# A four-layer graph network: row-statistics, K/Q split and residual addition of the last layer on GpSimd, and the third layer's second product in plain float32

## The diff under test

In the last layer, ScalarE now evacuates K and Q as they are into `lo_s`, and GpSimd makes the high part from it and subtracts in place; the bank is free after ScalarE's copy. The storing queue waits for GpSimd's split. The scaling of a pair of row blocks is one VectorE instruction instead of two, the addition of the input goes to GpSimd, and of the row statistics only the first step (`bn_stats`) stays on VectorE: GpSimd joins the two halves of each row's statistics with small tensor operations. In the third layer, the second product takes the rectified rows and the weights in float32, without the split; ScalarE only rectifies, and VectorE evacuates the product with its bias added, which ScalarE did. The split of the second weights is gone too.

```diff
+
+
+class RowNormPool:
...
+    def vector(self, nc, dve, y, n, slot):
+
+        for t in range(self.width):
+            nc.vector.bn_stats(self.stats[:, slot, t, :], y[:, t, :]).then_inc(self.stats_done, 1)
...
+    def pool(self, nc, pool, y, out, n, slot):
+
+        w, own = self.width, 5 + 9 * n
+        shape = [P, w, C]
+        mean, var = self.mv[:, slot, :, 0], self.mv[:, slot, :, 1]
+        half_and_count = self.consts[:, 0:2, :].rearrange("p k w -> p w k")
+        diff, rstd = self.diff[:, slot, :], self.rstd[:, slot, :]
+        pool.wait_ge(self.stats_done, (n + 1) * w)
+        pool.sem_inc(self.passed, 1)
+        nc.gpsimd.tensor_tensor(self.sums[:, slot], self.stats[:, slot, :, 1:3], self.stats[:, slot, :, 4:6], ALU.add).then_inc(self.own, 1)
+        nc.gpsimd.tensor_tensor(diff, self.stats[:, slot, :, 1], self.stats[:, slot, :, 4], ALU.subtract).then_inc(self.own, 1)
+        pool.wait_ge(self.own, own + 1)
+        pool.sem_inc(self.passed, 1)
+        nc.gpsimd.tensor_tensor(self.mv[:, slot], self.sums[:, slot], half_and_count, ALU.mult).then_inc(self.own, 1)
+        pool.wait_ge(self.own, own + 2)
+        pool.sem_inc(self.passed, 1)
+        nc.gpsimd.tensor_tensor(diff, diff, diff, ALU.mult).then_inc(self.own, 1)
+        pool.wait_ge(self.own, own + 3)
+        pool.sem_inc(self.passed, 1)
+        nc.gpsimd.tensor_tensor(y, y, mean[:, :, None].broadcast_to(shape), ALU.subtract).then_inc(self.own, 1)
+        pool.wait_ge(self.own, own + 4)
+        pool.sem_inc(self.passed, 1)
+        nc.gpsimd.tensor_tensor(diff, diff, self.consts[:, 2, :], ALU.mult).then_inc(self.own, 1)
+        nc.gpsimd.tensor_tensor(rstd, var, self.consts[:, 3, :], ALU.add).then_inc(self.own, 1)
+        pool.wait_ge(self.own, own + 7)
+        pool.sem_inc(self.passed, 1)
+        nc.gpsimd.tensor_tensor(diff, diff, rstd, ALU.add).then_inc(self.own, 1)
+        pool.wait_ge(self.own, own + 8)
+        pool.sem_inc(self.passed, 1)
+        nc.gpsimd.tensor_tensor(rstd, diff, self.consts[:, 4, :], ALU.pow).then_inc(self.own, 1)
+        pool.wait_ge(self.own, own + 9)
+        pool.sem_inc(self.passed, 1)
+        nc.gpsimd.tensor_tensor(out, y, rstd[:, :, None].broadcast_to(shape), ALU.mult).then_inc(self.normed, 1)
...
                                      accum_out=cols[:, mt:mt + 1]).then_inc(s["ev_done"], 1)
             act.wait_ge(s["w_ps"], 1)
-            nc.scalar.copy(wt_f[:], pw[:]).then_inc(s["wt_done"], 1)
+            nc.scalar.copy(wt_f[:], pw[:, 0:H]).then_inc(s["wt_done"], 1)
+            nc.scalar.copy(l2.w2[:], pw[:, H:2 * H]).then_inc(s["wt_done"], 1)
 
...
-            split_weights(nc, dve, ((wt_f[:, 0:H], l2.w1_hi[:], l2.w1_lo[:]), (wt_f[:, H:2 * H], l2.w2_hi[:], l2.w2_lo[:])), s["w_split"])
+            split_weights(nc, dve, ((wt_f[:], l2.w1_hi[:], l2.w1_lo[:]),), s["w_split"])
+            dve.wait_ge(s["wt_done"], 2)
 
 
...
@@ -1109,14 +1177,12 @@
         t2 = norm_tiles(Mem(nc, ctx, "l2p"), 1)
         stats2 = m.sb("stats2", [P, NB * HALVES * 6])
         r_f = m.sb("r_f", [P, 2, KH, N])
-        r_hi, r_lo = m.sb("r_hi", [P, 2, KH, N], F32R), m.sb("r_lo", [P, 2, KH, N], F32R)
         z = r_f[:, :, 0, :]
         y = r_f[:, :, 1, :].rearrange("p g (t c) -> p g t c", c=C)
         norm = RowNormScalar(m, NT)
...
@@ -1145,12 +1211,13 @@
         def _(pe):
             def product(at):
                 b, par = at(0)
+                if not isinstance(b, int) or b >= 2:
+                    pe.wait_ge(s["o_done"], b - 1)
                 for n in range(HALVES):
                     for k in range(KH):
-                        pe.wait_ge(s["r_lo"], b * KH + k + 1)
-                        for i, (w, v) in enumerate(((l2.w2_hi, r_hi), (l2.w2_hi, r_lo), (l2.w2_lo, r_hi))):
-                            last = nc.tensor.matmul(ps[par][:, n, :], w[:, k * P:(k + 1) * P], v[:, par, k, n * BANK:(n + 1) * BANK],
-                                                    start=k == 0 and i == 0, stop=k == KH - 1 and i == 2)
+                        pe.wait_ge(s["r_done"], b * KH + k + 1)
+                        last = nc.tensor.matmul(ps[par][:, n, :], l2.w2[:, k * P:(k + 1) * P], r_f[:, par, k, n * BANK:(n + 1) * BANK],
+                                                start=k == 0, stop=k == KH - 1)
                 last.then_inc(s["o_ps"], 1)
 
             def turn(at):
@@ -1172,18 +1239,9 @@
                 for k in range(KH):
                     nc.scalar.activation(r_f[:, par, k, :], l2.hT[:, k, bass.ds(b * N, N)], ACT.Relu,
                                          bias=t1["shift"][:, k:k + 1], scale=t1["scale"][:, k:k + 1]).then_inc(s["r_done"], 1)
-                act.wait_ge(s["r_done"], (b + 1) * KH)
-                nc.scalar.copy(r_hi[:, par, 1], r_f[:, par, 1]).then_inc(s["r_hi1"], 1)
 
             def first(at):
-                if ahead := at(1):
-                    rectify(*ahead)
-                if now := at(0):
-                    b, par = now
-                    act.wait_ge(s["o_ps"], b + 1)
-                    act.sem_inc(s["passed"], 1)
-                    nc.scalar.activation(oT[:, bass.ds(b * N, N)], flat(ps[par]), ACT.Identity,
-                                         bias=l2.p2[:, 0:1]).then_inc(s["o_done"], 1)
+                rectify(*at(0))
 
             def second(at):
                 if now := at(0):
@@ -1208,23 +1266,15 @@
                 batch_norm_terms(nc, dve, l2.stats[:, k, :], l2.p1[:, 1, k:k + 1], l2.p1[:, 2, k:k + 1], t1,
                                  (s["own1"], s["var1"], s["rstd1"]), k, s["bn1"])
 
-            def split(b, par):
-                for k in range(KH):
-                    if k == 0:
-                        dve.wait_ge(s["r_done"], b * KH + 1)
-                        nc.vector.tensor_copy(r_hi[:, par, k], r_f[:, par, k]).then_inc(s["r_hi0"], 1)
-                    dve.wait_ge(s[f"r_hi{k}"], b + 1)
-                    nc.vector.tensor_tensor(r_lo[:, par, k], r_f[:, par, k], as_f32(r_hi[:, par, k]), ALU.subtract).then_inc(s["r_lo"], 1)
-
             def first(at):
-                if ahead := at(1):
-                    split(*ahead)
-                if now := at(0):
-                    b, par = now
-                    dve.wait_ge(s["o_done"], b + 1)
-                    for n in range(HALVES):
-                        nc.vector.bn_stats(stats2[:, bass.ds((b * HALVES + n) * 6, 6)],
-                                           oT[:, bass.ds(b * N + n * BANK, BANK)]).then_inc(s["stats"], 1)
+                b, par = at(0)
+                dve.wait_ge(s["o_ps"], b + 1)
+                dve.sem_inc(s["passed"], 1)
+                nc.vector.tensor_scalar(oT[:, bass.ds(b * N, N)], flat(ps[par]), l2.p2[:, 0:1], None, ALU.add).then_inc(s["o_done"], 1)
+                dve.wait_ge(s["o_done"], b + 1)
+                for n in range(HALVES):
+                    nc.vector.bn_stats(stats2[:, bass.ds((b * HALVES + n) * 6, 6)],
+                                       oT[:, bass.ds(b * N + n * BANK, BANK)]).then_inc(s["stats"], 1)
 
             def second(at):
                 b, par = at(0)
@@ -1235,7 +1285,7 @@
                 dve.wait_ge(s["y_done"], b + 1)
                 norm.vector(nc, dve, y[:, par], b, par)
 
-            over_graphs(dve, 1, 0, first)
+            over_graphs(dve, 0, 0, first)
             dve.wait_ge(s["stats"], NB * HALVES)
             batch_norm_terms(nc, dve, stats2[:], l2.p2[:, 1:2], l2.p2[:, 2:3], t2, (s["own2"], s["var2"], s["rstd2"]), 0, s["bn2"])
             over_graphs(dve, 0, 0, second)
...
         y = m.sb("y", [P, 2, 2, C])
-        norm = RowNorm(m, 2)
+        norm = RowNormPool(m, 2)
         pS = [m.ps(f"pS{k}", [P, HALVES, BANK]) for k in range(2)]
...
-                done(sp, "x_left", b * NP + ORDER.index((K, 1)) + 1)
+                sp.wait_ge(s["split_done"], (b - 1) * 4 + 2)
                 for g in range(4):
                     for h in range(NH):
                         load_k(sp, par, g, h, (hi_s, lo_s)[g % 2], s["k_in"])
...
                 if st == 22 and (later := at(st + STEPS)):
-                    done(sp, "x_left", later[0] * NP + ORDER.index((Q, 1)) + 1)
-                    sp.sem_inc(s["sp_passed"], 1)
+                    sp.wait_ge(s["split_done"], (later[0] - 1) * 4 + 4)
+                    sp.sem_inc(s["passed"], 1)
                     done(sp, "s_ps", (later[0] - 1) * STEPS + STEPS // 2)
...
 
+            def split(b, par, kind, n):
+
+                part, use = slice(n * BANK, (n + 1) * BANK), (b - 1) * 4 + 2 * (kind == Q) + n
+                done(pool, "x_left", b * NP + ORDER.index((kind, n)) + 1)
+                pool.sem_inc(s["pool_passed"], 1)
+                nc.gpsimd.tensor_copy(hi_s[:, part], as_f32(lo_s[:, part])).then_inc(s["high_done"], 1)
+                pool.wait_ge(s["high_done"], use + 1)
+                pool.sem_inc(s["pool_passed"], 1)
```

(83 more changed lines are left out.)

## The computation

```python
def _layernorm(x, axis=-1, eps=1e-05):
    m = jnp.mean(x, axis=axis, keepdims=True)
    v = jnp.var(x, axis=axis, keepdims=True)
    return (x - m) / jnp.sqrt(v + eps)
...
def _L2_gnn_ref(features, A, W1, b1, g1, be1, W2, b2, g2, be2):
    ...
    h = jax.nn.relu(_batchnorm(x @ W1.T + b1, g1, be1))      # 8192 rows, 256 hidden
    out = h @ W2.T + b2                                      # the second product, 128 out
    out = _batchnorm(out, g2, be2)
    return out.reshape(b, n, -1)

def _L3_gnn_ref(h, W, adj):
    B, N, IN_DIM, OUT_DIM, H = (2, 2048, 128, 128, 4)
    HEAD_DIM = OUT_DIM // H
    ...
    qkv = h @ W
    qkv = qkv.reshape(Bn, Nn, 3, H, HEAD_DIM).transpose(2, 0, 3, 1, 4)
    q, k, v = (qkv[0], qkv[1], qkv[2])
    mask = jnp.where(adj == 0, -jnp.inf, 0.0)
    scores = jnp.einsum('bhid,bhjd->bhij', q, k) / np.sqrt(HEAD_DIM) + mask
    attn = jax.nn.softmax(scores, axis=-1)
    out = jnp.einsum('bhij,bhjd->bhid', attn, v)
    return out.transpose(0, 2, 1, 3).reshape(Bn, Nn, OUT_DIM)
x = _layernorm(x + _L0_gnn_ref(x, adj, ...), axis=-1)
x = _layernorm(x + _L1_gnn_ref(x, adj, adj, ...), axis=-1)
x = _layernorm(x + _L2_gnn_ref(x, adj, ...), axis=-1)
x = _layernorm(x + _L3_gnn_ref(x, L3_gnn_W, adj), axis=-1)
```

## Baseline

| | |
|---|---|
| measured time, median of 3 | 1547.32 us (1546.93 to 1550.23) |
| the profiled execution: its time, its span | 1547.39 us, 1545.6 us |
| busy over the span: TensorE, VectorE, ScalarE, GpSimd | 92%, 68%, 60%, 17% |
| busy from 1057 to 1129 us (a 72 us stretch of the last layer): TensorE, VectorE, ScalarE, GpSimd | 71.78, 64.32, 65.04, 10.35 us |
| the same from 1129 to 1201 us | 68.58, 60.98, 61.37, 8.27 us |
| TensorE's granted clock from 830 to 870 us, and from 1057 to 1489 us | 0.87, 1.00 of full speed |

### Its profile

One profiled execution on the slowest core, in us unless ns is written; L12 is line 12 of the kernel. 1 busy time (PEld: TensorE's weight loads), 2 busy tenths in 40 slices (PEclk: granted clock), 3 DMA queues, 4 the chain that ended last, 5 costly groups with the idle time before them and its releaser, 6 DMA issues. The chain is left out here.

```text
span 1545.6 us, 28123 instructions
## 1 busy us (share of the span) xinstructions
PE 1415.1 (92%) x9396; PEld 1106.4 (72%) x9396; DVE 1052.1 (68%) x2145; ACT 926.6 (60%) x1682; POOL 267.7 (17%) x406
## 2 busy tenths in 40 slices
PE   5999999979999999999499653899999999999997
PEld 3788888858888888888388432666666666666665
DVE  5988888933341242331477774789888898889897
ACT  3666666642141142321423766789888998889896
POOL 1244434310010010100360013011111111111112
PEclk9999999999999999999799875899999999999999
DMA  7000000000000000000000000342332223231310
GB/s 221 1 1 1 0 0 0 0 25 1 1 0 0 0 0 0 0 0 0 13 1 1 0 0 19 91 92 61 81 71 64 63 66 73 53 84 41 89 39 15
DMA packets 39940, 48.98 MB, mean 32 GB/s; under 512 B 8480, under 2 KB 26272, under 8 KB 39840
## 3 DMA queue, kind: packets, MB, share of 16 engines
q1 hardware_dynamic: 39456, 46.89, 12.4%
q10 hardware_dynamic: 384, 0.79, 0.2%
HBM read 9.90 MB, written 4.19 MB: 9 GB/s over the span
## 5 line engine op out<-in xcount | busy, mean ns | idle before, releaser
L1576 DVE CUSTOM_DVE_ANT_0 l_e_s<-l_pS,keep_neg_a 128x1024 f32<-128x1024 f32 x256 | 311.8, 1218 | 30.2 <-PE l_pS L1455 24.5
L1524 ACT ACTIVATE l_e_s<-l_e_s,l_rmin 128x1024 f32<-128x1024 f32 x256 | 296.5, 1158 | 16.2 <-DVE l_rmin L1576 15.7
L1438 PEld LDWEIGHTS l_pE<-keep_ident,l_e_s 128*128 128x128 f32 x2048 | 221.3, 141 | 97.5 <-issue 83.0
L1438 PE MATMUL l_pE<-keep_ident,l_e_s 128*128 128x128 f32 x2048 | 279.5, 279 | 7.8 <-issue 2.3
L679 PE MATMUL l_ps<-graph_a2t,l_n_hi 128*128 128x512 f32 x512 | 201.0, 393 | 4.8 <-DVE l_n_lo L802 4.8
L679 PE MATMUL l_ps<-graph_a2t,l_n_lo 128*128 128x512 f32 x512 | 200.2, 391 | 0.0
L1455 PE MATMUL l_pS<-l_k,l_q 128*128 128x512 f32 x512 | 192.3, 457 | 8.0 <-DMA l_q<-l_lo_s 8.0
L1532 ACT COPY l_et<-l_pE 128x512 f32<-128x512 f32 x256 | 148.8, 581 | 32.5 <-PE l_pE L1438 30.3
L1585 DVE COPY l_et<-l_pE 128x512 f32<-128x512 f32 x192 | 132.0, 688 | 16.0 <-PE l_pE L1438 15.2
L1469 PE MATMUL l_pV<-l_et,l_v_n 128*32 128x256 f32 x2048 | 136.4, 385 | 0.0
L140 POOL TENSOR_TENSOR l_ln_ve<-l_ln_mv,l_ln_consts 128x2 f32<-128x2 f32 x64 | 12.8, 200 | 675.0 <-DVE l_ln_mv L127 675.0
(11 more groups left out here) (225 smaller groups left out, 2581.4 us busy)
## 6 DMA issues: line engine op xcount, KB each, us to landing
l_q<-l_hi_s SPq DMA_DIRECT2D x128, 64.0 KB, 2.0
l_q<-l_lo_s SPq DMA_DIRECT2D x124, 64.0 KB, 2.0
l_k<-l_hi_s SPq DMA_DIRECT2D x56, 128.0 KB, 2.4
l_k<-l_lo_s SPq DMA_DIRECT2D x56, 128.0 KB, 2.4
keep_x_all<-in_x SPq DMA_DIRECT2D x8, 512.0 KB, 7.0
l_a_f<-in_adj SPq DMA_DIRECT2D x8, 512.0 KB, 10.4
out_x<-l_y SPq DMA_DIRECT2D x32, 128.0 KB, 1.8
l_k<-l_k SPq DMA_DIRECT2D x12, 128.0 KB, 2.8
```

The lines of the kernel that those rows point to most:

```text
L1438: last = nc.tensor.transpose(pE[k][:, j * P:(j + 1) * P], e_s[:, st % 4, (4 * k + j) * P:(4 * k + j + 1) * P], keep.ident[:])
L1524: nc.scalar.activation(e_s[:, st % 4, :], e_s[:, st % 4, :], ACT.Exp, bias=rmin[:, st:st + 1], scale=-1.0, accum_out=rsum[:, st // 8, st % ...
L1576: nc.vector.tensor_tensor_reduce(out=e_s[:, st % 4, :], in0=pS[st % 2][:].rearrange("p a b -> p (a b)"), in1=keep.neg_a[:, 2 * ib + i2, :] ...
```

## On the chip

The edit cost 2.6% of the run time.

The changed kernel took 1588.86 us (median of 4, 1587.1 to 1592.15) against 1548.78 us for the kernel before in the same comparison: a ratio of 1.0261, with a 95% interval of 1.0238 to 1.0285. It is 40 us slower. The profiled execution's span grew by 44.8 us, from 1545.6 to 1590.4 us; the changed kernel's profiled execution took 1592.15 us, the longest of its four, so this is more than the 40 us between the medians.

What follows compares the result with a forecast made beforehand. TensorE was taken to bound the last layer, and after the change the third layer's second product alone. Terms 7 + 2 + 0.5 + 3 - 1 = 11.5 us less, rounded down to 10.5, gave 1537 us, between 1532 and 1543.5.

Steps and rivals of the forecast that it cites:

- GpSimd's split starts the K loads about 1 us later: Last layer: GpSimd's two operations, with a subtraction of 512 columns, start the K loads about 1 us later.
- ScalarE waits about that much longer: Last layer: ScalarE, already waiting 1.7 us per graph for the K loads before writing Q, waits about 1 us longer.
- the layer still 3 us shorter: Last layer as a whole, with the later K loads counted against the gains: 3 us less.
- The gain set against it: Last layer: TensorE's waits for VectorE's low parts, 5.8 us over six graphs, should go because ScalarE's copy frees the bank.
- The gain in the third layer: Third layer: second product 7 us less, bound by TensorE alone; first product's wait for cast and subtraction gone, 2 us less.
- The half microsecond for the weights' split: Third layer: dropping the split of the second weights saves 0.5 us.
- TensorE is the bound in the last layer, so relieving VectorE buys little: Last layer: TensorE busy 71.78 of 72 us, VectorE and ScalarE with about 7 us to spare, so relieving VectorE gains little.
- The longer chain at the end costs 1 us: End of the program: the longer chain there adds 1 us.
- The other side: Last layer: late exponentials idle TensorE 2 us per graph, GpSimd slows VectorE: 14 us more, 1551 us; chance of slower 0.06.

## Review

### Why the prediction was wrong

**The main cause.** The forecast was 1537 us, and the kernel took 1588.9 us. The change put GpSimd's split of K (and of Q) ahead of its normalisation of a finished pair of row blocks. The store of that pair waits for the normalisation, and it stands ahead of the 16 K loads (and the next store ahead of the 16 loads of Q's first half) in the same queue. So both sets of loads start about 4 us later (4.3 us for K, 3.6 us for Q): the K loads 7.3 us instead of 3.0 us after ScalarE begins to evacuate K's second half, the Q loads about 7.5 instead of 3.9 us. With nothing changed but the store put behind the loads, the kernel took 1535.1 us. With the last layer of the kernel before and seven small extra loads ahead of the K loads and seven ahead of the Q loads, which hold them up by as much, it took 1590.5 us. The first removes the loss with all of GpSimd's work in place, the second makes it without any of GpSimd's new work.

**How the lateness becomes time.** The chain of a graph is: K's low part, 16 issues of about 0.63 us each (10.1 us in all at the fastest; in five of six graphs of the changed kernel an issue among the last four took longer, and it was 10.4 to 11.8 us), the last load landing, then ScalarE writes Q. In the kernel before ScalarE already waited 1.7 us per graph for that chain; there was no slack for 4 us more. ScalarE now waits 6.6 us per graph, and TensorE stands. The queue's order in the changed kernel, from 1140 to 1172 us:

```profile
1153.62 0.37 SPq L1411 DMA_DIRECT2D out_x<-l_y  x1
1154.14 2.44 SPq L1374 DMA_DIRECT2D l_k<-l_hi_s  x4
...
1161.71 3.67 SPq L1374 DMA_DIRECT2D l_k<-l_lo_s  x4
```

ScalarE and TensorE at the end of that chain, in the changed kernel (two views, ScalarE from 1143 to 1175 us, TensorE from 1160 to 1175 us):

```profile
1167.25 0.60 ACT L1586 ACTIVATE l_lo_s<-l_p_prep 128x512 f32<-128x512 f32 x1 [6.77 <-DMA l_k<-l_lo_s]
```

```profile
1167.90 2.08 PE L1500 MATMUL l_p_prep<-l_xT,keep_w_qkv 128*128 128x512 f32 x2 [4.43 <-ACT l_lo_s L1586]
```

The Trainium skill says the same of where such a wait sits ("DMA: Bandwidth & Descriptors", section "Anatomy of one DMA — SWDGE (gpsimd) path", told there beside DMAs that GpSimd issues, where here SyncE issues them): the DMA engines do not wait on semaphores, "any semaphore wait happens on the issuing sequencer before dispatch". The trace agrees: K's low part was ready at 1149.68 us, and the queue issued nothing until 1153.62 us, when the store's wait was over.

**"GpSimd's split starts the K loads about 1 us later": the step that failed.** The prediction compared the durations of two ways to split, and that comparison was fair: 0.61 + 1.28 us on GpSimd against 0.69 us on VectorE. With the store out of the way the loads even start 2.87 us after the evacuation begins, where the kernel before has 3.03: there VectorE's split was over after 1.33 us, and the loads waited 1.7 us longer for the store. GpSimd's split is over after 2.84 us, still ahead of the 3.03 us, so by these numbers the slower split alone would not have made the loads late. What was left out is that the loads don't wait for the split alone. Both streams are in order: GpSimd's, where the normalisation now follows the split, and the storing queue's, where the store precedes the loads. The split (2.1 us from the start of its cast to its end) and a normalisation that grew from 2.3 to 3.75 us now come one after the other; before, they ran side by side on two engines. The lateness was 4.3 us and not 1 us.

**"ScalarE waits about that much longer", with the layer still 3 us shorter: also missed.** ScalarE waited 4.9 us per graph longer, and TensorE's idle time in the last layer grew by 37.3 us, from 26.0 to 63.3 us. The Q loads were not considered at all, and with the K loads on time they still cost half of the loss: with the store behind the K loads only, the kernel took 1561.4 us, between 1588.9 (neither) and 1535.1 us (both). Nor was one microsecond as cheap as forecast: with the split put back on VectorE the K and Q loads are 1.2 us late, and the last layer took 596.8 us, where it took 589.1 us with the last layer as before and 586.1 us with the store behind the loads. The gain set against it was smaller than the prediction had it, too. Its 5.8 us of TensorE's waits for VectorE's low parts add up waits of matmuls and of weight loads: 2.2 and 1.5 us are the same three waits, the other 2.1 us are of weight loads while the matmuls went on, so TensorE stood for 1.5 us. With the store behind the loads these waits are gone, as forecast.

**The clock.** The prediction counted no cost of it in the last layer. TensorE's matmuls are the same 4,928, and they took 15.0 us longer in all. Four stretches of the changed kernel across one such gap (length, busy us of TensorE, its weight loads, VectorE, ScalarE, GpSimd, granted clock, DMA share, GB/s):

```profile
1148.00:1163.00 15.00, 15.00 (x138) 9.85 (x137) 13.58 (x26) 11.83 (x23) 5.37 (x13) 1.00 0.51 115
1163.00:1168.00 5.00, 0.57 (x6) 0.34 (x4) 0.30 (x2) 0.75 (x2) 0.00 (x0) 0.93 0.48 106
1168.00:1172.00 4.00, 4.00 (x17) 2.67 (x17) 0.95 (x1) 3.92 (x8) 2.93 (x4) 0.66 0.00 0
1172.00:1178.00 6.00, 6.00 (x58) 4.61 (x60) 4.13 (x9) 4.76 (x10) 3.98 (x11) 1.00 0.01 2
```

TensorE was fully busy at 2.4 GHz, then had 0.57 us of work in 5 us, and after that the granted clock was 0.66 for 4 us, so that part of them ran at 1.2 GHz. Then it was back. Behind the wait for the Q loads, which ended at 1190.23 us, it was 0.65 from 1190 to 1194 us. The Trainium skill calls the low level the default state, which activity releases ("TensorE: Matmul & The Clock Gate", section "What's actually happening"); that the clock falls behind the gap and comes back with work is what these rows show. These gaps are paid twice, as idle time and as slow matmuls behind them. Not every gap is: in the kernel before TensorE stood for 2.30 us ahead of 1185.70 us, and the granted clock stayed at 1.00 around it.

**The gain in the third layer: right.** The forecast for this part was 9.5 us. The second product was forecast to take 7 us less and to start 2 us sooner after the first rectification. Its starts span 29.3 us instead of 36.3 us, and it starts 1.3 us after the first rectification (864.7 to 866.0 us) instead of 3.3 us (862.95 to 866.2 us). The half microsecond for the weights' split is not to be seen: the stage began 1.7 us later in this trace (864.66 against 862.95 us), and why is not settled; in the traces of the kernels that share this part it began between 863.5 and 865.1 us. Alone, this part of the change took the kernel to 1537.5 us, 11.9 us less than the kernel before (9.9 to 15.2), while its trace shows everything ahead of the last layer 7.9 us shorter; another 2.2 us lie in the last layer, whose code is unchanged, and their cause is open.

**"TensorE is the bound in the last layer, so relieving VectorE buys little": it fits, but the size is not shown.** With the store behind the loads the last layer takes 586.1 us with the relief (VectorE busy for 464.0 us); with the last layer as before it takes 589.1 us (502.0 us). That is 3.0 us for 38 us of VectorE's work, and the forecast was 3 us. But the two also differ in the place of the store, the same code took 591.3 us in another trace, and of the times (1535.1 and 1537.5 us) the intervals overlap. The last layer of the kernel before with only its store moved was not run. Nor is TensorE the bound everywhere: the 71.78 us of 72 are the fuller of the two stretches in the table of the kernel before, and in the other, one graph as well, TensorE was idle for 3.4 us.

**"The longer chain at the end costs 1 us": right in kind.** The last normalisation, which the final store waits for, takes 3.7 us on GpSimd (1584.29 to 1588.01 us) instead of 2.3 us (1540.95 to 1543.27 us), and the 0.4 us of aggregation on VectorE ahead of it is gone.

**The other side.** The prediction named the right place for a loss, ScalarE held at Q's evacuation until TensorE runs dry, but priced it at 2 us per graph with GpSimd slowing VectorE. TensorE's idle time and its slower matmuls grew by 52.3 us over seven graph changes, 7.5 us each, part of it at a second place, the wait for the Q loads. GpSimd slows VectorE by nothing that can be seen: the mask and row minimum of 1024 columns took 1218 ns before and 1221 ns after, and with the store behind the loads the loss is gone although GpSimd is busy for 184 us as in the changed kernel.

### What to carry to other kernels

Before work moves to an idle engine, list what already stands in that engine's program behind the new place, and who waits for it; then do the same for every DMA queue that holds a wait for it, down to the transfers that stand behind that wait. An engine that is busy for 12% of the time, and for 29% with the new work, can still delay the critical chain, because its stream is in order. Look in the trace, too, at what a transfer waits for before the change: here the K loads already waited for the store and not for the split, so the durations of two ways to split said nothing about when the loads would start. A store that nothing waits for belongs behind the loads that a chain waits for: here, with the new work on GpSimd, its place was worth 54 us; the relief of VectorE, for which the work was moved, brought 2.5 us, and that is not clear of the spread of the runs.

### What the runs showed of the hardware

Lateness was not charged at one rate. Four kernels with the third layer changed show it: the last layer as before, as changed with the split put back on VectorE, as changed with the aggregation put back on VectorE, and as changed. From 3.0 to 4.2 us for the K loads (3.9 to 5.1 for Q) the last layer grew by 7.7 us over seven graph changes, 1.1 us each, or by 10.7 us against the 586.1 us of the kernel with the store behind the loads, which has VectorE's relief too. From there to 5.9 us for K and 6.0 us for Q it grew by 20.2 us (2.9 us each), and to 7.3 and 7.5 us by another 26.6 us (3.8 us each), in steps of 1.2, 1.7 and 1.4 us for K. In their traces TensorE's idle time in the layer was 24.0, 29.9, 43.8 and 63.3 us, and its matmuls, always 4,928, took 565.1, 566.9, 573.2 and 580.3 us: the first step cost almost no slow matmuls, the later ones 6.3 and 7.1 us of them.

Seven loads of only 16 KB held the queue for 4.32 us, 0.62 us each, as long as most issues of a load of 64 KB or 128 KB took to the next one (0.63 us): for these sizes the number of issues set the time that the queue took, and not the bytes. The exceptions are the last group of the K loads (3.67 us instead of 2.50 us for four in the graph shown) and some groups of the Q loads; why they take longer is open.
